# An attention and mixture-of-experts kernel: the head reordered on all engines, and the first 27 instead of the first 11 expert tiles multiplied in float32, with the halves of w13 made by VectorE between tiles

**Trace summary.** The page is one execution under the profiler, slowest core; times in us unless marked ns, Lnnn a source line. Parts: engine busy times, 40 slices in busy tenths (PEclk is TensorE's granted clock), DMA queues, the critical chain, the costliest instruction groups (busy, mean ns, idle before and its releaser), DMA issues.

```text
span 249.7 us, 6030 instructions
## 1 busy us (share of the span) xinstructions
PE 226.2 (91%) x1696; PEld 194.9 (78%) x1697; DVE 157.5 (63%) x632; ACT 161.3 (65%) x560; POOL 156.4 (63%) x177
## 2 busy tenths in 40 slices
PE   8879889899889998999999999999999999990791
PEld 8857778698785665888888878898989899880791
DVE  2877786596869897444444466776766644179034
ACT  5466733946792665777777777777777777790053
POOL 5597464677437777777777771177777777777000
PEclk9999858979985999999999999999999999996598
DMA  6999995111401244444444495333333331153655
GB/s 159 388 363 385 392 442 220 46 54 53 125 18 59 88 138 131 134 140 137 137 137 137 137 90 160 84 95 95 95 95 95 95 95 55 53 152 116 198 171 150
DMA packets 40873, 36.89 MB, mean 148 GB/s; under 512 B 8355, under 2 KB 37027, under 8 KB 40470
## 3 DMA queue, kind: packets, MB, share of 16 engines
q1 hardware_dynamic: 36528, 27.76, 36.1%
q0 software_dynamic: 4320, 8.89, 11.5%
q10 hardware_dynamic: 6, 0.01, 0.0%
HBM read 18.81 MB, written 17.83 MB: 147 GB/s over the span
## 4 chain that ended last, share of the span: by engine, by line
PE 69%; DVE 10%; ACT 8%; POOL 5%; issue 3%; DMA 3%; POOLq 0%; SPq 0%; DVEq 0%
PE pair L1908 15%; PE pair L1817 7%; PE pair L1818 7%; PE pair L1819 7%; PE pair L1902 7%; POOL yo L645 4%; PE pair L1714 4%; PE pair L1796 3%; PE pair L1661 3%; ACT squares L684 3%; PE pair L1727 2%; PE pair L1824 2%; PE pair L1768 2%; DMA x<-in_query 2%; DVE xn L1053 2%
## 5 line engine op out<-in xcount | busy, mean ns | idle before, releaser
L602 POOL DMA_INDIRECT xg<-xn,slots x64 | 62.6, 978 | 29.4 <-issue 17.4
L1908 PEld LDWEIGHTS pair<-w,hidt 128*128 128x128 f32 x348 | 50.2, 190 | 15.2 <-issue 10.0
L1908 PE MATMUL pair<-w,hidt 128*128 x348 | 54.9, 280 | 0.2 <-issue 0.2
L739 ACT ACTIVATE gate<-pair 128x256 f32<-128x256 f32 x87 | 33.4, 383 | 24.6 <-PE pair L1819 18.0
L1164 DVE TENSOR_TENSOR hid<-pair,gate 128x256 f32<-128x256 f32 x87 | 36.6, 421 | 16.6 <-ACT gate L739 16.2
L645 POOL DMA_INDIRECT yo<-fill,out_rows x39 | 37.9, 971 | 11.9 <-issue 9.5
L628 POOL DMA_INDIRECT yab<-yg,slots x32 | 30.3, 948 | 20.0 <-issue 20.0
L1159 DVE TENSOR_TENSOR xl<-pair,xh 128x128 fp32r<-128x128 f32 x76 | 22.1, 291 | 30.4 <-ACT xh L730 30.2
L1661 PE MATMUL pair<-ones 128*128 128x128 bf16 x433 | 32.2, 245 | 9.4 <-DMA yo<-fill,out_rows 8.0
L1661 PEld LDWEIGHTS pair<-ones 128*128 128x128 bf16 x433 | 30.5, 112 | 9.8 <-DMA yo<-fill,out_rows 8.1
L1817 PE MATMUL pair<-w13h,xh 128*128 x76 | 36.6, 482 | 0.6 <-DVE xl L1159 0.6
(11 more groups left out here) (203 smaller groups left out, 393.0 us busy)
## 6 DMA issues: line engine op xcount, KB each, us to landing
xe<-xg SPq DMA_DIRECT2D x22, 256.0 KB
xg<-zero SPq DMA_DIRECT2D x6, 512.0 KB, 9.2
yg<-ye SPq DMA_DIRECT2D x12, 256.0 KB
xg<-fill SPq DMA_DIRECT2D x1, 2600.0 KB, 15.6
w<-in_w SPq DMA_DIRECT2D x1, 2048.0 KB, 13.3
yab<-yo SPq DMA_DIRECT2D x4, 512.0 KB, 5.6
out_x<-x SPq DMA_DIRECT2D x7, 256.0 KB
x<-in_query SPq DMA_DIRECT2D x3, 512.0 KB, 11.6
```

Source lines behind the costliest of these rows:

```text
L602: pool.indirect_dma_start(out=xg[r], out_offset=bass.IndirectOffsetOnAxis(ap=slots[:, i, k:k + 1], axis=0), in_=xn2[:, k, 0:W if r == NB - ...
L739: nc.scalar.activation(gate[:, k % 2, :], pb[2 + k % 2][:, 0:F], ACT.Silu).then_inc(s_silu, 1)
L1908: ins = T.matmul(pb[6 + k % 2][:, 0:D], hidt[:, k % 2, c * P:(c + 1) * P], w2[:, bass.ds(col + c * D, D)], start=(c == 0), stop=(c == FC - 1))
```

**Timings so far.**

| what | value |
|---|---|
| time, median of 3 runs (lowest to highest) | 249.93 us (249.33 to 253.88) |
| the profiled execution's own time | 251.6 us |
| its span | 249.7 us |
| busy in the span: PE, DVE, ACT, POOL | 226.2, 157.5, 161.3, 156.4 us |
| 0 to 30 us: PE, DVE busy | 25.49, 21.10 us; granted clock 1.00, 1.00, 0.94 by tens |
| 30 to 40 us: PE, DVE busy | 9.07, 5.93 us; granted clock 0.55 |
| 40 to 70 us: PE, DVE busy | 27.89, 22.53 us; granted clock 0.97, 0.86, 1.00 by tens |
| 70 to 80 us: PE, DVE busy | 9.10, 8.49 us; granted clock 0.66 |
| 80 to 100 us: PE, DVE busy | 18.66, 17.66 us; granted clock 0.99 to 1.00 |
| 100 to 210 us: PE, DVE busy | 109.81, 63.35 us; granted clock 1.00 |
| 210 to 249.7 us | last tiles, scatter of the results, sums, final norm |

**Task.**

```python
x = query                                             # (8, 512, 128)
x = x + layernorm(attn(layernorm(x)))
x = x + layernorm(ffn(layernorm(x)))

def attn(x):                                          # 16 heads of 8
    q, k, v = split(x @ w_qkv.T + b_qkv)
    q, k, v = (fft_over_tokens(t)[:64] * freq_t for t in (q, k, v))
    scores = sum(real(q * conj(k)), axis=-1)          # one per head and frequency
    out = real(fft_back(softmax(scores over frequencies) * v))
    return out @ w_out.T + b_out

def ffn(x):
    logits = x @ router_w                             # 8 experts
    top_vals, top_idx = top_k(logits, 2)
    weight = softmax(top_vals)
    hidden = silu(x @ w1[e]) * (x @ w3[e])            # 128 -> 256
    return sum over the two picked experts e of weight * (hidden @ w2[e])
```

**Modification.** The diff moves work and waits:

- Loads: the third and fourth group of tokens come earlier, w13 comes after the expert weights instead of before them.
- GpSimd no longer makes any half of w13. VectorE makes all 8 high and all 8 low pieces, one pair of pieces for each two tiles of tiles 11 to 26.
- Tiles 0 to 26 (before: 0 to 10) use the one float32 product. The first three turns of 8 tiles (before: one) are written out instead of looped.
- The statistics of token groups 2 and 3 are no longer finished together but one after the other, group 2 before the second pair's filters.
- Within the head, logits, scores, transforms, table loads and norms are reordered on TensorE, ScalarE and VectorE. Six of eight normed tiles of the second batch are made by VectorE instead of four.
- The product of tile 0 is placed ahead of the last copies of the output weights; the `keep_busy` group of 24 ahead of the tiles is gone, one of the logits is 24 long instead of 20 and runs for both middle pairs.

```diff
--- before.py
+++ after.py
@@ -67,8 +67,9 @@
 LT = BTURNS[NB - 1] * STEP
 USED = 2 * BT[NB - 1] + E - 1
 END = STEP - (LT - USED)
-SPLITS, POOL_LOW = 8, 3
-WHOLE = STEP + AHEAD
+SPLITS = 8
+PLAIN = 3
+WHOLE = PLAIN * STEP + AHEAD
 W = D + 2
 ZW = D + E
...
         RANKED = (0, 1), (1, 2), (2, NG)
         ROOT_SEED, ROOT_STEPS = 0x5F3759DF, 3
 
-        BY_ACT = TG + TS
+        BY_ACT = TG + 2
         LAST_RANK = NB - 1
 
         block = ctx.enter_context(nc.Block())
@@ -463,11 +463,10 @@
             sp.dma_start(x[:, TS:TG, :], x_dram[0][:, TS:TG, :]).then_inc(s_x[0], 16)
             sp.dma_start(front[:], front_in).then_inc(s_front, 16)
             tokens_in(1)
+            tokens_in(2)
             sp.dma_start(back[:], back_in).then_inc(s_back, 16)
-            sp.dma_start(w13[:], w13_in).then_inc(s_w13, 16)
-            tokens_in(2)
+            tokens_in(3)
             sp.dma_start(xt[0][:, 0:TG * P], xt_in[:, 0:TG * P]).then_inc(s_xt0, 16)
-            tokens_in(3)
             sp.dma_start(xt[0][:, TG * P:RING * P], xt_in[:, TG * P:RING * P]).then_inc(s_xt2[0], 16)
             sp.wait_ge(s_zero, 1)
             zeros(0)
@@ -475,6 +474,7 @@
             sp.dma_start(w2t,
                          w2_in.rearrange("p (e n) -> p e n", n=FC * D)).then_inc(s_we, 16)
             zeros(1)
+            sp.dma_start(w13[:], w13_in).then_inc(s_w13, 16)
             sp.wait_ge(s_fill, 1)
             sp.dma_start(xg[NB - 1].rearrange("(p j) w -> p (j w)", p=P), fill[:].rearrange("p j w -> p (j w)")
                          ).then_inc(s_xgz[NB - 1], 16)
@@ -551,6 +551,7 @@
                 pool.wait_ge(s_brest, 1)
                 nc.gpsimd.tensor_copy(b_mid[:], b_rest[:]).then_inc(s_bmid, 1)
                 pool.wait_ge(s_bmid, 1)
+                pool.wait_ge(s_var1, 1)
                 nc.gpsimd.tensor_tensor(b_rest[:], b_rest[:], b_mid[:], ALU.subtract).then_inc(s_brest, 1)
                 pool.wait_ge(s_bq, 4)
...
             pool.wait_ge(s_fqk, 1)
             nc.gpsimd.memset(fill[:], 0.0).then_inc(s_fillz, 1)
-            def high_of_w13(c):
-                part = slice(c * E * 2 * F // SPLITS, (c + 1) * E * 2 * F // SPLITS)
-                pool.wait_ge(s_w13, 16)
-                nc.gpsimd.tensor_copy(w13h[:, part], w13[:, part]).then_inc(s_w13h, 1)
-
-            def low_of_w13(c):
-                part = slice(c * E * 2 * F // SPLITS, (c + 1) * E * 2 * F // SPLITS)
-                pool.wait_ge(s_w13h, c + 1)
-                nc.gpsimd.tensor_tensor(w13l[:, part], w13[:, part], w13h[:, part].bitcast(F32), ALU.subtract).then_inc(s_w13l, 1)
-
...
             nc.gpsimd.tensor_copy(xn2[:, EARLY_TILES:NT, D], token_row).then_inc(s_tokens, 1)
-            high_of_w13(0)
-            high_of_w13(1)
-            pool.wait_ge(s_of, 1)
-            low_of_w13(0)
-            low_of_w13(1)
-            high_of_w13(2)
-            low_of_w13(2)
-            for c in range(POOL_LOW, SPLITS):
-                high_of_w13(c)
             norm1(2, 0, TG)
             norm1(NG - 1, 0, TS)
 
...
@@ -762,44 +748,46 @@
             bias_picks()
             deviations1(group(0), 1)
             norm1(0, 0, TS)
+            last_bias_pick()
             spectrum(0)
             deviations1(group(1), 2)
-            norm1(1, 0, TS)
+            norm1(1, 0, 2)
+            router_out()
+            norm1(1, 2, TS)
             load_table(ACT.Exp)
             exponents(0)
-            router_out()
             spectrum(1)
             router_products_out()
+            load_table(ACT.Sqrt)
             of_out(0)
+            deviations1(group(2), 3)
             z_out(0)
-            load_table(ACT.Sqrt)
             squares2(0, 0)
             squares2(0, 1)
             deviations2(0)
             load_table(ACT.Exp)
             exponents(1)
-            load_table(ACT.Sqrt)
-            deviations1(slice(2 * TG, NT), 3)
 
             of_out(1)
             z_out(1)
+            load_table(ACT.Sqrt)
+            deviations1(group(3), 4)
+            spectrum(2)
+            deviations3(0)
             norm1(NG - 1, TS, TG)
-            deviations3(0)
-            spectrum(2)
             norm3(0, 0, 2)
             squares2(1, 0)
-            norm3(0, 2, TS)
             squares2(1, 1)
             deviations2(1)
             load_table(ACT.Exp)
             exponents(2)
-            norm3(0, TS, TG)
+            norm3(0, 2, TG)
 
             of_out(2)
             z_out(2)
             load_table(ACT.Sqrt)
+            spectrum(3)
             deviations3(1)
-            spectrum(3)
             squares2(2, 0)
             squares2(2, 1)
             deviations2(2)
@@ -807,24 +795,23 @@
             exponents(3)
             act.wait_ge(s_gap, EARLY_TILES // TG)
             nc.scalar.activation(e2[:, 0:EARLY_TILES], gap[:, 0:EARLY_TILES], ACT.Exp, scale=-1.0).then_inc(s_e2, 1)
-            load_table(ACT.Sqrt)
             norm3(1, 0, 2)
 
             of_out(3)
             output_weights(0)
             z_out(3)
+            load_table(ACT.Sqrt)
             output_weights(1)
             squares2(3, 0)
             squares2(3, 1)
             deviations2(3)
             deviations3(2)
-            norm3(1, 2, TS)
+            output_weights(2)
+            whole(0, 0)
             load_table(ACT.Silu)
-            output_weights(2)
             output_weights(3)
-            whole(0, 0)
+            silu(0, 0)
             whole(1, 1)
-            silu(0, 0)
...
-            def tile_step(j, k, turn, late=False, last=False, first=False):
+            def tile_step(j, k, turn, late=False, last=False, plain=False):
                 if not (last and k + 1 >= END):
                     hidden_out(j + 1, k + 1)
-                if first and k + AHEAD + 1 < WHOLE:
+                if plain and j + AHEAD + 1 < WHOLE:
                     whole(j + AHEAD + 1, k + AHEAD + 1)
                 elif not (last and k + AHEAD + 1 >= END):
                     high(j + AHEAD + 1, k + AHEAD + 1)
@@ -862,9 +849,9 @@
             hidden_out(0, 0)
             whole(3, 3)
             silu(2, 2)
-            for k in range(STEP):
-                tile_step(k, k, 0, first=True)
-            with act.Fori(1, LAST) as turn:
+            for j in range(PLAIN * STEP):
+                tile_step(j, j % STEP, j // STEP, plain=True)
+            with act.Fori(PLAIN, LAST) as turn:
                 for k in range(STEP):
                     tile_step(turn * STEP + k, k, turn)
...
@@ -1154,8 +1137,18 @@
                                 vw[:].rearrange("p s (h e) -> p (s h) e", e=HD),
                                 wide(small[:, M:M + NH], HD), ALU.mult).then_inc(s_of, 1)
 
+            def high_of_w13(c):
+                part = slice(c * E * 2 * F // SPLITS, (c + 1) * E * 2 * F // SPLITS)
+                V.tensor_copy(w13h[:, part], w13[:, part]).then_inc(s_w13h, 1)
+
+            def low_of_w13(c):
+
+                part = slice(c * E * 2 * F // SPLITS, (c + 1) * E * 2 * F // SPLITS)
...
@@ -1335,7 +1328,9 @@
             dve.wait_ge(s_fqk, 1)
             stats1(1)
             moments1(1, 2, 2)
+            stats1(2, 0, 2)
             scales1(1, 2, 2)
+            stats1(2, 2, 6)
             filtered(0)
             largest(0)
             negated(0)
@@ -1346,27 +1341,31 @@
             centred_weights()
             spread(0)
             V.tensor_copy(tri[:], tri_f).then_inc(s_const, 1)
-            stats1(2)
+            stats1(2, 6, TG)
+            moments1(2, 3, 3)
+            stats1(3, 0, 2)
+            scales1(2, 3, 3)
+            stats1(3, 2, TS)
             filtered(1)
-            stats1(3)
+            stats1(3, TS, TG)
             largest(1)
             negated(1)
-            moments1(2, NG, 3)
+            moments1(3, NG, 4)
             for g in range(NB - 1):
...
@@ -1425,114 +1424,111 @@
             scales2(2)
             y_part(2)
             x_part(2)
+            x1_of(2, 0)
+            x1_of(2, 1)
             total(3)
-            x1_of(2, 0)
+            x1_moments(2, 0)
             inverted(3)
-            x1_of(2, 1)
+            x1_of(2, 2)
             weighted(3)
-            x1_moments(2, 0)
-            x1_of(2, 2)
             x1_moments(2, 1)
+            x1_of(2, 3)
             spread(3)
-            for t in range(3, TG):
+            for t in range(4, TG):
                 x1_of(2, t)
-                x1_moments(2, t - 1)
+                x1_moments(2, t - 2)
+            x1_moments(2, TG - 2)
             x1_moments(2, TG - 1)
             halves3(2)
             squared3(2)
             variance3(2)
-            norm3(1, TS, TG)
+            norm3(1, 2, TG)
 
             scales2(3)
             inverted3(2)
             x1_of(3, 0)
             shifts3(2)
             x1_of(3, 1)
-            y_part(3)
             x1_moments(3, 0)
-            x_part(3)
             x1_of(3, 2)
             x1_moments(3, 1)
+            y_part(3)
+            x1_of(3, 3)
+            x_part(3)
```

(212 more changed lines are left out.)

26 lines of the change are left out of this document (13 added, 13 removed).

**Outcome.** Slower: a run takes 5.1% more time than it did.

| | before | changed |
|---|---|---|
| median of 4 runs | 249.72 us | 262.71 us (260.51 to 263.10) |
| ratio, 95% interval | | 1.0507 (1.0433 to 1.0582) |
| profiled execution, its span | 251.6, 249.7 us | 262.42, 260.4 us |

A forecast was written before the change was run, and what follows sets the result against it. Chains of waits through four engines bound the head, VectorE tiles 0 to 11, TensorE those after. An earlier head (4 us) and cheaper tiles summed to about 7 us won, slightly discounted: 243.5 us, 8 in 10 between 238.5 and 248.5.

The forecast's parts named there:

- That the head would win 4 us: Head: about 1 us of wait, 2 us of slow transforms and perhaps 1 us at tile 0 go; first product near 71 us.
- That the clock would be no worse: Head and first tiles: about 2 us of slow-clock transforms go, and an earlier tile 0 may escape some slow clock.
- the strongest way to a slower kernel: Head wins nothing, clock stays low over tiles 0 to 10, 2.65 us each: 258 us; chance of slower 0.06.
- That the tiles would win: Tiles 0 to 26: 1.62 us each, before 2.1 to tile 11; 27 tiles end at 114.7 us, before 121.9.
- The price of a float32 tile: Expert tiles: one float32 product costs 0.86 us in place of three of 0.24, so 1.62 us a tile.
- That the rest keeps its length: Behind tile 26: the loop and the 36 us tail keep their length.
- the sum: Whole kernel: head and tiles 0 to 26 together win about 7 us, a little of it discounted.

**Why the prediction was wrong.**

The prediction said 243.5 us with a range of 238.5 to 248.5 us. The kernel takes 262.7 us, 5.1% more than before. The main cause is that the reordered head made TensorE wait twice, in its fixed order, for data that came late: 2.6 us from 14.4 us on for a load of turned tokens, and 4.4 us from 38.6 us on for routing counts. Each wait was followed by some ten microseconds at half clock (granted clock 0.50). With both reorderings undone and all the rest of the change kept, the ratio to the kernel before fell from 1.051 to 1.006 (1.000 to 1.012).

- **That the head would win 4 us.** This is the step that failed. The prediction had the first tile's product start some 4 us earlier, by two costs of the kernel before: a 1 us wait for GpSimd's normed rows, and sixteen transform products at half clock. The wait did go away; eight of the sixteen products were still at half clock. Nothing was summed for what the new order puts on the same path, though the diff had it all. The changed kernel reaches the inverse transform of pair 0 6.5 us later, that of pair 3 8.3 us later, and VectorE's product of the first tile 5.7 us later.
- **The first new wait.** Half of the logits of pair 0 now stand ahead of its scores, and read a load that was issued at 8.83 us behind the other loads and landed at 16.93. The kernel before read the same data at 24.9 us. Putting these products back gave a ratio of 1.032 (1.015 to 1.049) in place of 1.051 (1.043 to 1.058); as the intervals overlap, this gain is not shown by itself. It did not bring the first pair back to its old time (27.4 us in place of 22.2), because TensorE still stood still 1.4 us for weights that are now loaded behind one more group of tokens, then 1.05 and 0.94 us for VectorE, and the clock fell all the same. The remaining 5 us of lateness of the first pair is thus from the order of the loads, the small gaps and the clock together; they were not separated.
- **The second new wait.** ScalarE's deviations of the last token group were moved, with their table load of 1.28 us, behind the attention output of pair 1. VectorE's reciprocal of them stood where it stood before, ahead of the counts, and VectorE sat idle 2.7 us; the sum of the counts was at the same time moved ahead of a transform on TensorE. The deviations alone put back cut TensorE's wait to 1.6 us, kept the clock at 1.00 from 43 to 52 us (in its trace a half clock from 61 to 68 us came instead), shortened the step between the first two pairs from 21.3 to 15.7 us, and gave a ratio of 1.034 (1.023 to 1.044). The move of the sum on TensorE was not undone, so how much of the 4.4 us it would have hidden is not shown; the 1.6 us that stay are not in the kernel before. Most of the head's loss at the first tile was this second wait: with only the logits put back, VectorE's product of tile 0 started at 82.7 us, with both at 78.2, in the changed kernel at 83.15 and before at 77.5.
- **That the clock would be no worse.** The prediction named as the strongest way to a slower kernel that the head wins nothing and the clock is low over the first tiles. The changed kernel does have a low clock there, from 83 to 89 us, but so had the kernel before (73 to 80 us), and the eleven tiles took 1.8 us more, not the 6 us priced. The new cost of the clock was earlier. With only filler products put into the first gaps, the wait stayed and the clock from 18 to 28 us was 1.00 in place of 0.50; the work behind the wait took 8.3 us in place of 11.7. What this gave the whole kernel is not settled (ratio 1.038, 1.024 to 1.051), as the second wait stands behind it. The Trainium skill, in "TensorE: Matmul & The Clock Gate", section "The HAM clock gate", says that "the default state is throttled, and activity releases the throttle". The trace of the changed kernel agrees that idle time comes before each fall. It also shows that activity does not bring the clock back at once: TensorE was busy for 10.00 of the 10 us from 18 to 28 us and the clock was 0.50 throughout. The rest of the clock's course is not explained: in the kernel before it fell at 73.2 us, 9 us behind TensorE's last gap of over 0.3 us.
- **That the tiles would win.** The prediction had 2.1 us a tile shrink to 1.62 at once when VectorE's low pieces go, 5.4 us by tile 11 with the head's clock included, less 2.2 us for the float32 tiles. The price of a float32 tile was right: 1.63 us a tile in tiles 11 to 26, no wait for the w13 pieces. The gain was too large, and in part misread: the product at 98.19 us that was taken for the start of tile 11 is tile 12's. Tile 11's starts at 95.77 us, 20.8 us behind tile 0's, so that the kernel before took 1.9 us a tile, and 1.62 would have won 3.0 us. TensorE's records in the kernel before, tiles 11 and 12:

```profile
95.77 0.50 PE L1817 MATMUL pair<-w13h,xh 128*128 x1
...
98.19 0.49 PE L1817 MATMUL pair<-w13h,xh 128*128 x1 [0.57 <-DVE xl L1159]
```

  With the 27 float32 tiles and VectorE's w13 pieces alone put into the kernel before, 1.86 us were won by tile 11 and 1.72 us given back by tile 27 (by VectorE's products), and the time was the same, ratio 1.002 (0.996 to 1.009). There the first three tiles still waited for VectorE's routing; from then on TensorE set the pace. In the changed kernel the first eleven took even 22.3 us, before 20.5. The low clock of 83 to 89 us lies on the first of them, and a third new wait on the fourth: VectorE stands still 1.4 us for the sum of the counts of the last batch, which the change places two tiles later on TensorE, and goes from tile 3 to tile 4 in 4.0 us in place of 1.8.
- **That the rest keeps its length.** It did. From the gathers of batch 1 to the last scatter GpSimd works 68.4 us in both kernels. This also says what the sum should have ended at: not the end of tile 86 but the results of tile 47, for which these gathers wait. They start 10.2 us later in the changed kernel, and the span is 10.7 us longer.

What stays open is the last 0.6% with both parts undone. Fillers in the first gaps did not remove it (ratio 1.011, 1.005 to 1.017), and in that trace the first tile came 0.9 us earlier than before and tile 27 1.35 us later, so what is left lies between them: the float32 tiles (2.0 us more from tile 11 to 27) and the wait between tiles 3 and 4 (1.3 us more). Neither was taken out of this kernel. A later scatter of batch 0, which now ends at 74 us in place of 64 and keeps the rows of tile 0 waiting 0.5 us, was seen in the trace of the changed kernel and not tried either.

**What to carry to other kernels.**

A reordering is priced by asking of each moved instruction when its last input lands in the profile of before, and what stands behind it in that engine's order; a product moved forward to fill a gap is a new wait if its load is not there yet. An operation moved back on one engine must be followed through the others: here one moved table load and the operation behind it on ScalarE stopped VectorE for 2.7 us, and TensorE for 4.4 us behind it. (The Trainium skill, in "ScalarE: Activation LUTs", section "What ACT_TABLE_LOAD costs", gives about 1283 ns for the load itself; every one in these traces took 1.28 us.) When a slower helper engine ends the kernel, as GpSimd does here, the sum goes to the last thing that engine waits for, not to the last tile on TensorE. And a row of the chain of waits is counted off before it is called the start of a certain tile: one tile too far made 3.0 us of possible gain look like 5.4.

**What the hardware showed that was not expected.**

- A gap of 2.6 us on TensorE was followed by 0.50 of the clock from 18 to 28 us, although TensorE was busy for all of it; a gap of 4.4 us by 0.50 from 43 to 52 us, busy for 9.00 of 9 us. With the first gap filled by products on constants the clock was 1.00 from 18 to 28 us.
- Several smaller gaps were followed by the same: with the logits put back, gaps of 1.4, 1.05 and 0.9 us between 13.5 and 19 us stood ahead of the same half clock as the one of 2.6 us. In the kernel before, gaps of 0.8 and 1.5 us between 10 and 16.5 us did not: its clock was 1.00 until 28.9 us. Each is one execution.
- GpSimd's gathers and scatters of 128 rows took 0.94 to 1.08 us each with 0.30 us between two; 55 of them in a row made 68.4 us in both kernels.
- VectorE's conversion of a 128x512 piece to its high half takes 0.42 us, its low half by subtraction 0.68 us.
